# Who copies the weights' columns into the message tile: ScalarE or VectorE

**Profiler page.** The page is one execution under the profiler, slowest core; times in us unless marked ns, Lnnn a source line. Parts: engine busy times, 40 slices in busy tenths (PEclk is TensorE's granted clock), DMA queues, the critical chain, the costliest instruction groups (busy, mean ns, idle before and its releaser), DMA issues. The chain is left out here.

```text
span 7015.5 us, 89283 instructions
## 1 busy us (share of the span) xinstructions
PE 5002.7 (71%) x22343; PEld 3999.4 (57%) x22344; DVE 2958.3 (42%) x6988; ACT 1460.9 (21%) x3779; POOL 3401.8 (48%) x3180
## 2 busy tenths in 40 slices
PE   2887587995755486999996753334926688689858
PEld 1777455774334264888886743333626567567645
DVE  5655673221434375001012022114742577567754
ACT  1000473332000083000000320002913122112221
POOL 1777474777277583000001235774833377567710
PEclk8555797997877698999997875556958788889878
DMA  2999461000499773444453546885716488678820
GB/s 71 349 347 327 147 204 38 1 1 1 149 337 336 237 233 118 127 126 126 127 147 103 189 131 170 236 235 153 241 56 197 126 263 261 192 231 266 261 61 23
DMA packets 832044, 1217.88 MB, mean 174 GB/s; under 512 B 120548, under 2 KB 617805, under 8 KB 831849
## 3 DMA queue, kind: packets, MB, share of 16 engines
q1 hardware_dynamic: 386681, 514.07, 24.9%
q0 software_dynamic: 143680, 378.88, 18.6%
q10 hardware_dynamic: 301488, 322.74, 13.1%
HBM read 840.14 MB, written 374.71 MB: 173 GB/s over the span
## 5 line engine op out<-in xcount | busy, mean ns | idle before, releaser
L570 POOL DMA_INDIRECT logit_rows<-tab,src_a x832 | 823.2, 989 | 340.4 <-issue 229.6
L570 POOL DMA_INDIRECT max_rows<-tab,src_a x832 | 786.7, 946 | 383.9 <-issue 238.0
L689 PE MATMUL ps_a<-msg,sel 128*128 128x264 f32 (+2 forms) x2496 | 628.6, 400 | 120.8 <-DVEq L621 68.1
L1565 POOL DMA_INDIRECT moe_x<-xn,slot x100 | 97.2, 972 | 1218.8 <-POOLq L93 1188.9
L689 PEld LDWEIGHTS ps_a<-msg,sel 128*128 128x128 f32 x2496 | 453.2, 191 | 296.1 <-DVE acc L635 96.7
L1244 POOL DMA_INDIRECT counts<-put_n,put_at x400 | 476.8, 1192 | 251.0 <-issue 139.5
L1055 PE MATMUL ps_a<-hl,blocks 128*128 128x256 f32 x2600 | 578.0, 379 | 0.5 <-PE ps_a L1055 0.3
L1055 PEld LDWEIGHTS ps_a<-hl,blocks 128*128 128x128 f32 x2600 | 491.9, 190 | 78.1 <-issue 13.6
L570 POOL DMA_INDIRECT logit_rows<-tab_kv,src_a x416 | 395.9, 952 | 244.7 <-issue 116.5
L2004 DVE TENSOR_TENSOR_SCAN run<-same,run,ps_t 128x512 f32<-128x512 bf16 x416 | 508.2, 1263 | 0.9 <-PE ps_t L1932 0.9
L600 POOL TENSOR_TENSOR msg<-edge_rows,extra 128x1024 f32<-128x1024 f32 x208 | 394.7, 1904 | 199.8 <-DMA edge_rows<-slot_rows 125.3
(11 more groups left out here) (442 smaller groups left out, 9201.8 us busy)
## 6 DMA issues: line engine op xcount, KB each, us to landing
slot_rows<-logit_rows ACTq DMA_DIRECT2D x312, 512.0 KB
edge_rows<-slot_rows SPq DMA_DIRECT2D x312, 512.0 KB
blocks<-counts SPq DMA_DIRECT2D x390, 320.0 KB
seg_rows<-back ACTq DMA_DIRECT2D x208, 512.0 KB
counts<-zeros ACTq DMA_DIRECT2D x130, 320.0 KB
locs<-loc_slots SPq DMA_DIRECT2D x312, 128.0 KB
att<-in_attr_t SPq DMA_DIRECT2D x1248, 32.0 KB
wf<-in_L_ffn_W SPq DMA_DIRECT2D x57, 512.0 KB
```

What stands on the lines that cost most here:

```text
L570: self.nc.gpsimd.indirect_dma_start(out=self.rows[:, (n % Q) * Q + j, :], out_offset=None, in_=table, in_offset=bass.IndirectOffsetOnAxis( ...
L689: nc.tensor.matmul(ps_a[:, n % 8, 0:C], sel[:, b % 2, j, :], rhs, start=True, stop=True).then_inc(summed, 1)
L1565: nc.gpsimd.indirect_dma_start(out=g.moe_x, out_offset=bass.IndirectOffsetOnAxis(ap=slot[:, c, t:t + 1], axis=0), in_=xn[:, t, :], in_offs ...
```

**Old kernel.**

| | before |
|---|---|
| median of 3 runs | 7020.37 us (7017.74 to 7023.77) |
| profiled execution, its own time | 7017.28 us |
| span of the profile | 7015.5 us |
| PE busy | 5002.7 us (71%) |
| POOL busy | 3401.8 us (48%) |
| DVE busy | 2958.3 us (42%) |
| ACT busy | 1460.9 us (21%) |
| the copy of the weights' columns, L670, ACT | 312 instructions, 0.19 to 0.24 us each |

**Task.**

```python
e = exp(logits - m[seg])
s = segment_sum(e, seg, num_segments)            # the weights' own sums
num = segment_sum(e[..., None] * v[src], seg, num_segments)
out = num / s
```

**Patch.** The copy into `msg[..., D:C]` leaves ACT. DVE makes it with `tensor_copy`, once for groups 0 and 1 at the start, and then for group b + 2 ahead of the four adds of group b. It keeps its wait: `summed` has to show that PE has finished group b. `prepare`, which is left out here, ran only when `X` is 0, and no call has that.

```diff
+                def lay(i, b):
+                    dve.wait_ge(summed, i * W + b * Q + 4)
+                    v.tensor_copy(msg[:, b % 2, :, D:C], extra[:, ds(i * W + b * Q, Q), :]).then_inc(extra_set, 1)
+
                 def body(i, more):
                     for b in range(Q):
-                        if not X:
-                            if b + 1 < Q:
-                                prepare(i, b + 1)
-                            elif more:
-                                prepare(i + 1, 0)
+                        if b + 2 < Q:
+                            lay(i, b + 2)
+                        elif more:
+                            lay(i + 1, b + 2 - Q)
                         add(i, b)
 
-                if not X:
-                    prepare(0, 0)
+                lay(0, 0)
+                lay(0, 1)
...
                         act.wait_ge(summed, n * Q + 4)
-                        nc.scalar.activation(msg[:, n % 2, :, D:C], extra[:, n * Q:n * Q + Q, :], ACT.Copy).then_inc(extra_set, 1)
                         act.wait_ge(far_set, n + 1)
```

**Outcome.** New time over old: 1.0046, so close to no change.

| | before | after |
|---|---|---|
| median | 7019.54 us (8 runs) | 7052.19 us (8 runs, 7047.95 to 7054.71) |
| ratio to before, 95% interval | | 1.0046 [1.0035, 1.0057] |
| profiled execution, its own time | 7017.28 us | 7054.76 us |
| DVE busy | 2958.3 us | 3146.3 us |
| ACT busy | 1460.9 us | 1435.7 us |

The kernel became slower by 32.65 us, and the interval of the ratio puts it between 25 and 40 us. ACT lost 25 us of work and DVE gained 188 us, though what it took over is 312 copies of some 0.2 us each. The copies are not short any more. This is the view of the tile `msg` in the kernel after; the three durations are least, median and most in ns, and after them stand the starts of the first and the last one.

What follows compares the result with a forecast made beforehand. The loop through POOL and PE was taken to set the weighted sums' pace, 4.29 us a turn. DVE's 0 to 30 us and the held copy's some 95 us led to 7110 us, range 7020 to 7185 us.

Steps and rivals of the forecast that it cites:

- taking the copy away from ACT: Weighted sums: ACT's copy is made while PE still works on the group before, so removing it gives nothing.
- DVE's own work: DVE per group in the weighted sums: 2.1 to 2.25 us with the copy against 2.14 us, worth 0 to 30 us.
- DVE's wait ahead of a group: DVE's idle time before each group: 0.33 us, once in four groups 0.75 us, much of it for tile numbers.
- the copy's wait: On DVE ahead of the adds: it holds a group's adds until all its matmuls are done; no separate size given.
- POOL's product holds the copy off: Copy done at 2.1 us, first add about 2.9, PE starts then, not at 2.3; 0.6 us in 156 turns, some 95 us.
- The strongest way to a time that isn't slower: The copy never waits for POOL, DVE keeps its slack, the POOL-PE loop stays at 4.29 us: 7020 us; within 0.2% had 0.18.

**Why the prediction named the right side and the wrong size.**

The main cause, shown by the runs: DVE's `tensor_copy` into `msg` doesn't finish while POOL multiplies. In the changed kernel each copy that begins during a product, 306 of 312, is held until that product ends (median 0.87 us where the work is 0.17 us), the adds are held behind it, and PE, which needs the first add's PSUM buffer, waits: its turn of two groups went from 4.29 to 4.46 us in one call, from 4.34 to 4.53 us in another. With the copy made by a reduction, which isn't held, the kernel took 7023.84 us (ratio 1.0007 [0.9997, 1.0016]); with ACT's copy put back and the held copy still ahead of the adds, its result unread, 7055.0 us, as much as the changed kernel's 7052.19 us. Before the change the median was 7019.54 us beside the changed kernel and 7017.82 us beside the experiments.

Point by point:

- That taking the copy away from ACT gives nothing: right. With the copy on DVE but behind the adds the time was that of before, 7019.63 us against 7017.82 us. The trace had named ACT's copy as what ended PE's gap of 0.26 us; with that copy replaced by DVE's reduction the gap was still 0.23 to 0.26 us, and the trace mostly named POOL's product.
- That DVE's own work, 2.1 to 2.25 us a group with the copy against 2.14 us, is worth 0 to 30 us: the lower end holds. With the short reduction in that place DVE went through a group in as little as 2.09 us (2602.32 to 2604.41 us), the turn stayed at 4.29 us, and the interval of the ratio includes no change. The forecast gave DVE's wait ahead of a group as 0.33 us, once in four groups 0.75 us; in one more group of four it was 0.54 us.
- That the copy's wait holds the adds until all matmuls of the group are done: it does, and it costs nothing that shows. With ACT copying again and only this wait left on DVE the kernel took 7020.41 us, ratio 1.0003 [0.9994, 1.0013].
- That POOL's product holds the copy off, so that the copy is done 2.1 us and the first add 2.9 us after PE freed the message buffer, and PE starts there and not at 2.3 us; 0.6 us in each of 156 turns, 95 us: the mechanism was right, and this is the term that was mis-sized. PE freed the buffer at about 2602.8 us. The copy ended at 2604.91 us, 2.1 us later, as forecast. But the add ended at 2605.23 us, 2.4 us after the event, and PE started at 2605.28 us. The turn grew by 0.18 us and not by 0.6 us, and 156 turns make 28 us. The step that failed is the 0.8 us between the copy's end and the add's end: the reading of the tile numbers (0.4 us) and the add (0.42 us), one after the other. It measured 0.32 us: only the add of 0.41 us is there, begun 0.09 us before the copy's recorded end. With a held copy the next add starts 0.04 to 0.07 us before the product's recorded end (the medians of the three calls); with the short reduction it starts 0.5 to 0.6 us after the reduction. The reading of these rows is that DVE's queue goes on to the tile numbers while the copy is held; no run tests that by itself.
- With the term at 28 us in place of 95 us the forecast would have been about 7048 us, and not 7110 us; 7052.19 us were measured. The strongest way to a time that isn't slower, a copy that never waits for POOL, didn't come; the kernel with the reduction, which doesn't wait, shows that it would have ended at the time of before.

The Trainium skill, "SBUF — State Buffer", section "Who interferes with whom", says that VectorE's copies in a two-port mode and GpSimd's instructions take a shared pair of ports in turn, each for a whole instruction, and that `tensor_reduce` doesn't contend on trn2. The traces agree with that rule: copies of up to 1.93 us that end with a product of 1.90 us, and reductions of 0.15 to 0.19 us within one. That two ports are the reason is the page's; the runs show only who holds whom.

**What to carry to other kernels.**

Before a small SBUF-to-SBUF copy moves to VectorE, look at what GpSimd does at that moment: the copy may last as long as the rest of GpSimd's instruction, as it did here, and the trace then shows this as busy time of the copy. If it has to be there, put it behind the work that others wait for, or use an operation that isn't held (here a reduction over an axis of length 1). And when a held instruction is priced, add only what really has to follow the release: here 0.8 us were put behind it and 0.32 us were there. Then take off what the waiting engine would have stood anyway.

**What the runs showed of the hardware.**

- A held VectorE instruction looks long and not late: in the first call, the first copy that started beside a product (808.01 to about 809.9 us) took 1.93 us for 32 elements in each partition. DVE's timeline in the changed kernel:

```profile
803.65 0.27 DVE L639 COPY msg<-logits 128x32 f32<-128x32 f32 x2
808.03 1.93 DVE L639 COPY msg<-logits 128x32 f32 x1 [4.12 <-PE ps_a L691]
809.88 0.41 DVE L635 TENSOR_TENSOR acc<-acc,ps_a 128x264 f32 x1
```

- The two copies at 803.65 us show the contrast: 0.27 us for both together.
- The product on the other side was not lengthened: its median was 1.91 us in the first call and 1.90 us in the others, before, after and in each experiment's trace.
- Adds whose sums were all waiting in PSUM started 0.33 us apart and took 0.41 us each, as in the changed kernel at 2604.82 to 2605.82 us; before, when they followed PE's matmuls, they stood up to 0.44 us apart (2603.50 to 2604.76 us). So DVE made up part of what the held copy cost it.
